# Two attention stages: the order of TensorE's tiles within a step

## What was changed

First attention: a loop step handles two tiles. TensorE does both scores, the turn of one tile four back, the output's turn where one is due, both products with v, then the turn of the second tile. ScalarE and VectorE interleave their work for the two tiles in the same way. Of each 16 turned halves ScalarE copies 9 instead of 10. Products run 12 tiles behind the scores as before.

Second attention: a first-pass tile's two matmuls stand together, with one signal for both, and the 16 matmuls of a step stand as 1 turned, tile 0, 1 turned, tile 1, 3 turned, tile 2, 2 turned, tile 3, 1 turned. VectorE takes two minima instead of one before it copies the output from PSUM.

```diff
@@ stage_attention
-    V_LAG = 3 + LT + 1
-    by_act = (True, False, True, False, True) * 3 + (True,)
+    V_LAG = 4 + LT
+    by_act = (True, False, True, False) * 3 + (True, False, True, True)
...
         def tensor_program():
-            for s in range(N_TILES + V_LAG + 1):
+            for s in range(0, N_TILES + V_LAG + 4, 2):
                 if s < N_TILES:
                     score(s)
-                n, t = divmod(s - V_LAG - LT, LT)
+                    score(s + 1)
+                n, t = divmod(s - V_LAG - LT - 2, LT)
+                if 0 <= s - 4 < N_TILES:
+                    turn(s - 4)
                 if n >= 0 and t == 0:
                     turn_output(n)
                 if 0 <= s - V_LAG < N_TILES:
                     times_v(s - V_LAG)
-                if 0 <= s - 3 < N_TILES:
+                    times_v(s - V_LAG + 1)
+                if 0 <= s - 4 < N_TILES:
                     turn(s - 3)
...
         def scalar_program():
...
+            for s in range(0, N_TILES + V_LAG + 4, 2):
+                n, t = divmod(s - V_LAG - LT, LT)
+                for i in range(2):
+                    if 0 <= s - 2 < N_TILES:
+                        exponential(s - 2 + i)
+                    if n >= 0 and t == 0 and i == 0:
...
+                        nc.scalar.activation(ov[n % 2][:], po[:], ACT.Copy).then_inc(*s_ov.up())
+                    if 0 <= s - 4 < N_TILES:
+                        for g in range(2):
+                            copy_turned(s - 4 + i, g, act)
...
         def vector_program():
...
+            for s in range(0, N_TILES + V_LAG + 4, 2):
                 n, t = divmod(s - V_LAG - LT, LT)
+                for i in range(2):
+                    if s < N_TILES:
+                        minimum(s + i)
+                    if n >= 0 and t == 0 and i == 0:
+                        dve.wait_ge(s_exp, (n + 1) * LT)
+                        nc.vector.reciprocal(sums[n % 5][:], sums[n % 5][:]).then_inc(*s_rec.up())
+                    if 0 <= s - 4 < N_TILES:
+                        for g in range(2):
+                            copy_turned(s - 4 + i, g, dve)
+                n, t = divmod(s - V_LAG - LT - 2, LT)
                 if n >= 0 and t == 0:
                     output(n)
@@ stage_attention1
-        def score(u, g):
+        def score(u):
...
-            ps = ps_r.take(pe, u, (s_min, u + 1)) if g == 0 else ps_r.at[u]
-            nc.tensor.matmul(ps[:, g * BLK:(g + 1) * BLK], qs[0:ROWS, j, t * P:(t + 1) * P],
-                             ks[0:ROWS, j, g * BLK:(g + 1) * BLK], start=True, stop=True).then_inc(*s_score.up())
+            ps = ps_r.take(pe, u, (s_min, u + 1))
+            for g in range(L // BLK):
+                op = nc.tensor.matmul(ps[:, g * BLK:(g + 1) * BLK], qs[0:ROWS, j, t * P:(t + 1) * P],
+                                      ks[0:ROWS, j, g * BLK:(g + 1) * BLK], start=True, stop=True)
+            op.then_inc(*s_score.up())
...
         def tensor_program():
+            n_turned = n_first = 0
             for w in range(NW + TAIL):
-                for i in range(4):
+                for turned, first in ((1, 1), (1, 1), (3, 1), (2, 1), (1, 0)):
                     if 0 <= w - 4 < NW:
-                        score_turned(4 * (w - 4) + i, 0)
-                    if w < NW:
-                        score(4 * w + i, 0)
-                    if w < NW and i == 3:
-                        score(4 * w + i, 1)
-                    if 0 <= w - 4 < NW:
-                        score_turned(4 * (w - 4) + i, 1)
-                    if w < NW and i < 3:
-                        score(4 * w + i, 1)
+                        for _ in range(turned):
+                            score_turned(*divmod(8 * (w - 4) + n_turned, 2))
+                            n_turned = (n_turned + 1) % 8
+                    if w < NW and first:
+                        score(4 * w + n_first)
+                        n_first = (n_first + 1) % 4
...
@@ vector_program of stage_attention1
                 if w < NW:
                     minimum(4 * w)
+                    minimum(4 * w + 1)
                 n, odd = divmod(w - 7, 2)
                 if not odd and 0 <= n < N_HEADS:
                     take_output(n)
                 if w < NW:
-                    for i in range(1, 4):
-                        minimum(4 * w + i)
+                    minimum(4 * w + 2)
+                    minimum(4 * w + 3)
```

More of the change, by code:

```diff
@@ L558, in scalar_program @@
         def scalar_program():
[L559 to L570, removed]
+            for s in range(0, N_TILES + V_LAG + 4, 2):
[4 more added lines that the diff above has]
+                    if n >= 0 and t == 0 and i == 0:
+                        act.wait_ge(s_pv, n + 1)
+                        if n >= 2:
+                            act.wait_ge(s_ovT, n - 1)
+                        nc.scalar.activation(ov[n % 2][:], po[:], ACT.Copy).then_inc(*s_ov.up())
+                    if 0 <= s - 4 < N_TILES:
+                        for g in range(2):
+                            copy_turned(s - 4 + i, g, act)
         def minimum(s):
@@ L602, in vector_program @@
         def vector_program():
-            for s in range(N_TILES + V_LAG + 1):
-                if s < N_TILES:
-                    minimum(s)
+            for s in range(0, N_TILES + V_LAG + 4, 2):
                 n, t = divmod(s - V_LAG - LT, LT)
+                for i in range(2):
[8 more added lines that the diff above has]
+                n, t = divmod(s - V_LAG - LT - 2, LT)
                 if n >= 0 and t == 0:
                     output(n)
[L609 to L615, removed]
         def gpsimd_program():
@@ L802, in minimum @@
                 dve.wait_ge(s_mm, n - 1)
-            dve.wait_ge(s_score, 2 * (u + 1))
+            dve.wait_ge(s_score, u + 1)
             nc.vector.tensor_reduce(mn[n % 2][:, t:t + 1], ps_r.at[u][:], AX.X, ALU.min).then_inc(*s_min.up())
```

## The program it belongs to

```python
# block 0
scores = einsum('bhqd,bhkd->bhqk', q, k) / sqrt(hd) - torus_dist * torus_scale   # 4 x 16 x 1024 x 1024
out = einsum('bhqk,bhkd->bhqd', softmax(where(pad, NEG_INF, scores)), v)
# block 1
attn = softmax(einsum('bhqd,bhkd->bhqk', q, k) * hd ** (-0.5))
o = einsum('bhqk,bhkd->bhqd', attn, v)
```

## The kernel as it stood

| | before |
|---|---|
| median of three runs | 3962.01 us |
| profiled execution, its own time | 3961.7 us |
| its span | 3959.9 us |
| TensorE matmul / weight load | 3671.7 (93%) / 2449.5 us (62%) |
| VectorE | 2510.9 us (63%) |
| ScalarE | 2285.4 us (58%) |
| GpSimd | 1672.8 us (42%) |
| mean granted TensorE clock | 0.97 |

### One profiled run, no edit

The page is one execution under the profiler, slowest core; times in us unless marked ns, Lnnn a source line. Parts: engine busy times, 40 slices in busy tenths (PEclk is TensorE's granted clock), DMA queues, the critical chain, the costliest instruction groups (busy, mean ns, idle before and its releaser), DMA issues. The chain is left out here.

```text
span 3959.9 us, 68031 instructions
## 1 busy us (share of the span) xinstructions
PE 3671.7 (93%) x25924; PEld 2449.5 (62%) x25924; DVE 2510.9 (63%) x4095; ACT 2285.4 (58%) x3963; POOL 1672.8 (42%) x1931
## 2 busy tenths in 40 slices
PE   8997999999999987899999959799999999995999
PEld 7885666666666665778888845355555555552555
DVE  4335888888888867344431128676666666664987
ACT  2226888888888856222222218555555555554988
POOL 0004555555555557000000017466666666664554
PEclk9998999999999999999999979899999999997999
DMA  5445233333333179334431127823333333313221
GB/s 188 184 165 150 60 65 63 68 63 68 62 68 63 31 229 303 128 131 146 157 122 67 59 85 263 277 50 77 69 63 68 63 68 70 77 33 131 78 78 51
DMA packets 309604, 419.91 MB, mean 106 GB/s; under 512 B 90472, under 2 KB 167788, under 8 KB 309274
## 3 DMA queue, kind: packets, MB, share of 16 engines
q1 hardware_dynamic: 309280, 415.56, 37.4%
HBM read 257.34 MB, written 157.32 MB: 105 GB/s over the span
## 5 line engine op out<-in xcount | busy, mean ns | idle before, releaser
L790 ACT ACTIVATE PT<-st 128x512 f32<-128x512 f32 x1024 | 547.2, 604 | 482.4 <-PE st L722 473.6
L804 DVE TENSOR_REDUCE mn<-s 128x1 f32<-128x1024 f32 x512 | 598.6, 1219 | 336.8 <-PE s L713 236.5
L628 POOL TENSOR_SCALAR biastile<-dist,ascale 128x1024 f32<-128x1024 f32 x512 | 576.2, 1125 | 497.1 <-DVE mn L583 482.8
L866 POOL TENSOR_TENSOR two<-PT 128x1024 f32<-128x1024 f32 x256 | 608.6, 2378 | 364.9 <-ACT PT L790 364.8
L583 DVE CUSTOM_DVE_ANT_0 Sn<-sp,biastile 128x1024 f32<-128x1024 f32 x512 | 624.5, 1220 | 145.0 <-PE sp L489 113.5
L555 ACT ACTIVATE Sn<-Sn,mn 128x1024 f32<-128x1024 f32 x512 | 587.4, 1147 | 19.0 <-DVE mn L583 19.0
L521 PEld LDWEIGHTS pt<-ident,Sn 128*128 128x128 f32 x4096 | 440.5, 141 | 210.5 <-issue 206.7
L521 PE MATMUL pt<-ident,Sn 128*128 128x128 f32 x4096 | 561.6, 280 | 0.6 <-DVE PT L547 0.2
L713 PE MATMUL s<-KS,QS 96*128 96x512 f32 x1024 | 418.5, 432 | 79.1 <-DVE mn L804 46.5
L545 ACT ACTIVATE PT<-pt 128x512 f32<-128x512 f32 x640 | 369.4, 598 | 117.8 <-PE pt L521 117.8
L722 PE MATMUL st<-QS,KS 98*128 98x512 f32 x1024 | 421.6, 413 | 1.5 <-ACT PT L790 1.2
(11 more groups left out here) (257 smaller groups left out, 6099.8 us busy)
## 6 DMA issues: line engine op xcount, KB each, us to landing
QS<-s_qhi SPq DMA_DIRECT2D x128, 256.0 KB, 5.1
KS<-s_khi SPq DMA_DIRECT2D x128, 256.0 KB, 7.1
KS<-s_klo SPq DMA_DIRECT2D x64, 256.0 KB, 6.1
QS<-s_qlo SPq DMA_DIRECT2D x64, 256.0 KB, 6.9
Vp<-s_v SPq DMA_DIRECT2D x64, 256.0 KB, 7.7
s_o<-og SPq DMA_DIRECT2D x32, 512.0 KB, 4.1
xA<-in_x SPq DMA_DIRECT2D x8, 1024.0 KB, 5.8
s_qhi<-qstage SPq DMA_DIRECT2D x32, 256.0 KB, 2.0
```

What stands on the lines that cost most here:

```text
L628: nc.gpsimd.tensor_scalar(bt[s % 2][:], dist[:, t, :], K.ascale[:, n % H:n % H + 1], 1.0, ALU.mult, ALU.mult).then_inc(*s_bias.up())
L790: nc.scalar.activation(pT[n % 2][:, kb, g * BLK:(g + 1) * BLK], pst_r.at["st", u, g][:], ACT.Exp, scale=-1.0).then_inc(*s_exp.up())
L804: nc.vector.tensor_reduce(mn[n % 2][:, t:t + 1], ps_r.at[u][:], AX.X, ALU.min).then_inc(*s_min.up())
L866: nc.gpsimd.tensor_tensor(two[m % 6][:], pT[n % 2][:, 2 * k, :], pT[n % 2][:, 2 * k + 1, :], ALU.add).then_inc(*s_two.up())
```

## Timing with the edit

New time over old: 0.9837, so faster.

The kernel takes 3898.55 us after the change (median, 3894.05 to 3900.93), against 3962.82 us beside it: ratio 0.9837, 95% interval 0.982 to 0.9854, so 64 us less.

A forecast was written before the change was run, and what follows sets the result against it. TensorE's order was taken to set the pace. The first attention was to gain about 55 us less 5, the second about 60, giving 3852 us, between 3805 and 3905.

The forecast's parts named there:

- Second attention, expected 60 us: Second attention: whole tiles first and the output copy after the second minimum start TensorE's scores earlier, together about 60 us.
- the 0.85 that was expected: Second attention, 64 phases with the output copy: the last score waits only about 0.2 us, gaining 0.85 each, 54 us.
- the expected 0.15 to 0.3: Second attention, the other 64 phases: the first minimum starts one matmul earlier, an estimated gain of 0.15 to 0.3 us.
- fewer changeovers between kinds of matmul: First attention, TensorE: four changeovers for six per two tiles, 3.9 us for 4.12, about 55 us over 256 steps.
- minima, copies and buffers still come in time: First attention: VectorE, at about 1.8 us a tile in 1.95, is tight but delivers in time; 5 us taken off.
- The way to a slower time: First attention: VectorE's waits and second minimum cost 0.5 us a step, 128 us against 60, giving 4030 us; slower 0.04.

## Looking back

### Why the prediction was right on the time and wrong on where it comes from

The main cause of the 64 us is the second attention. With only its part of the change the kernel took 3898.44 us against 3965.14 before, 66.7 us less; the whole change took 3898.55 against 3962.82. The first attention's part, of which a gain of 50 us was expected, brought nothing that could be measured. Its saved changeovers gained 1.16 us a head, and two new waits of TensorE, 1.0 us a head together, took that back: with both waits gone the kernel took 3832.9 us. The forecast was 3852 us, and 3898.55 lies at the slow end of its range of 3805 to 3905: the width of the range held the time, not the account of the first attention.

- **Second attention, expected 60 us, measured 66.7: right.** It was said that the copy of the output, put behind the second minimum, and whole tiles first would let TensorE's last scores start earlier. Before, the last of four first-pass tiles waited for the second minimum, which stood behind the 0.68 us copy of the output. From a step's first matmul to the output's transposes it was 5.06 us; after the change it is 4.21 (2805.79 to 2810.00 in the trace), the 0.85 that was expected. In the other steps the phase of 16 matmuls fell from 4.52 to 4.30, within the expected 0.15 to 0.3. That makes 54 and 14 us in 64 heads; the forecast of 60 held some back for turned scores that might wait for exponentials, and their matmuls waited 1.2 us in all, before and after. The 0.85 does not follow from the forecast's own figures: 5.06 less the 3.9 that 16 matmuls need and less 0.2 of waiting is 0.96, and that 0.85 was met is in this part luck. Both halves of the change count: the copy behind two minima alone gave 36.8 us (3926.76), TensorE's order alone 29.2 us (3934.38), and they add up.
- **First attention, fewer changeovers between kinds of matmul: right, and a little undersized.** With two tiles in a step TensorE changes between kinds of matmul four times in place of six. A step of two tiles was reckoned at 3.9 us; a plain one takes 3.83, where two tiles took 4.12. The four score matmuls with their changeover take 1.01 us where 1.1 was reckoned. That is a gain of 0.29 us in each of 256 steps, 74 us for the expected 55.
- **First attention, "minima, copies and buffers still come in time": wrong. This step failed.** It was priced at 5 us for the whole attention, and it cost about 65. For this attention the forecast names no work of the helping engines that comes once a head, and there the waits are. With a step of two tiles, the products of a new head need the accumulator that ScalarE has still to copy out, and ScalarE did this only after an exponential of about 1.15 us: that step took 4.32 us in place of 3.83. And the turned output keeps one of three PSUM buffers until VectorE, at the very end of its step, has scaled it; the next step's first turn waits for that buffer: 4.36 us in place of 3.83. Together 1.0 us a head against the 1.16 gained, so a head went from 16.71 to 16.56 us. With the accumulator copied ahead of the exponential the kernel took 3863.36 us, with the output scaled before the last copy of its step 3860.11 us, with both 3832.9 us (before, on the same chip, 3965.14), and a head took 15.53 us. The work stayed the same in all of these, so the order on ScalarE and VectorE was the cause, not their load.
- **The way to a slower time**, VectorE's second minimum holding the next scores in every step: did not come. Plain steps show no wait, and with both waits gone VectorE worked 186 of 200 us while the score matmuls waited for its minima only 4.1 us in the whole attention.

A small part stays open. With both waits gone the head's period is 1.18 us shorter than before the change, 75.5 us in 64 heads, and the first attention gave 65.5. Most of the difference lies behind it. From the first attention's last output to the second attention's first score, the four traces with the first attention as before the change take 1143.9 to 1150.3 us and the four with the changed one, with or without the moves, 1152.1 to 1156.7, though the code of that stretch is the same. In the changed kernel this also used up the 5.5 us by which the last output came earlier (1402.3 for 1407.8). What makes this difference was not tried. Nor was the share of ScalarE's 9 halves in place of 10 measured alone.

### What to carry to other kernels

When two tiles share a step, walk through the rare work too (an accumulator's copy, an output's scaling), not only what every step does: each buffer it holds must be free before the next user in the new order, and here two waits of half a microsecond each, once a head, undid a gain of 0.29 us in each of its four steps. Put what frees a buffer that TensorE needs next ahead of long work on the helping engine; here it cost nothing that the times show. And measure pace by an instruction that comes once a head, not by TensorE's busy time.

The Trainium skill, Perfetto Trace Analysis, Optimization Strategy, says that the same gap repeated on the engine that should be saturated can mean too few buffers for the next tile. The trace agrees that such a gap can be a wait for a buffer: the turn's wait for VectorE comes 62 times, 22.0 us in all. It went away without a further buffer, with the scaling moved ahead of a copy.

### What the runs showed of the hardware

TensorE's busy time was no measure of its pace. Before the change the first attention shows it busy 200 of 200 us at 16.71 us a head; after it, 190.8 us at 16.56 us a head; with both waits gone 200 us again, at 15.53. The changeovers that were saved counted as busy, since the last matmuls of one kind last into the next: the four score matmuls from 912.40 last 1.17 us, and the turn starts at 913.41. The Trainium skill, Perfetto Trace Analysis (its opening note), calls matmul busy time a bad metric for how close a kernel is to its roofline, because matmuls are pipelined. As a measure of pace it misled in these traces too. So did the busy time of the weight loads: 126.5, 140.8 and 150.3 us in the same three stretches, 11% more in the second while a head became 1% shorter.

What a changeover costs depends on its pair. Estimates from the distances between starts, at 0.235 us for a score matmul (eight such in a row took 1.98 us in the second attention, with 0.1 for the start) and 0.85 for eight transposes with no cost from a turn to the scores: 0.17 us from scores to products (0.64 for two score matmuls, before the change), 0.12 from a turn to products (0.97), 0.14 from products to a turn (0.57 for eight products, 1.00 for 16), and 0.07 from scores to a turn (1.01 for four score matmuls). Two tiles paid 0.62 us before the change and pay 0.33 after it, which is the 0.29 saved.

After the score matmuls the turn's first weights load ahead of its first transpose, after the products they do not. TensorE's weight loads and matmuls after the change, one turn of each kind and the products between them:

```profile
913.19 1.02 PEld L521 LDWEIGHTS pt<-ident,Sn 128*128 128x128 f32 x8
...
913.41 1.04 PE L521 MATMUL pt<-ident,Sn 128*128 128x128 f32 x8
914.38 0.59 PEld L510 LDWEIGHTS po<-PT,Vp 128*32 128x32 f32 x16 [0.17 <-issue]
...
915.38 0.86 PEld L521 LDWEIGHTS pt<-ident,Sn 128*128 128x128 f32 x8 [0.41 <-issue]
915.38 1.09 PE L521 MATMUL pt<-ident,Sn 128*128 128x128 f32 x8
```

The load starts 0.22 us before the first transpose in the first case, and together with it in the second; the load of the products' weights starts together with the first product too. The Trainium skill, TensorE: Matmul & The Clock Gate, Step-by-step: what each phase is for, says that a weight load is pulled ahead of matmuls still in flight when its row groups do not conflict with theirs or when it goes into the background weight buffer. The first case agrees. Behind the products, matmuls that use 32 columns each, and ahead of them, the load was not shown ahead of its own matmul; what hinders it there was not tried.
